# Two transformer layers on Trainium2: dividing and taking out a round's attention values for two head pairs at once

## The chip, the cores and the metric

The kernel runs on the 8 cores of one Trainium2 chip. Each core works on one sequence of 512 tokens, with no exchange between cores. The metric is the device time of the slowest core, in microseconds (us).

## The reference

The program is two transformer layers with a width of 128, each an attention block and a feed-forward block with layer norms. Only the second layer's attention matters here:

```python
qkv = jnp.einsum('btc,oc->bto', x, wqkv)          # 16 heads of 64
q, k, v = jnp.split(qkv, 3, axis=-1)
q = _rope(_rmsnorm(q, q_norm_w), cos, sin)
k = _rope(_rmsnorm(k, k_norm_w), cos, sin)
attn = jnp.einsum('bhtd,bhsd->bhts', q, k) * scale
attn = jnp.where(causal, attn, -jnp.inf)
attn = jax.nn.softmax(attn, axis=-1)
out = jnp.einsum('bhts,bhsd->bhtd', attn, v)
return jnp.einsum('bte,ce->btc', out, wo)
```

After it come a residual with a layer norm, a router that picks two of eight experts a token, the experts (a gated GELU block), and the last layer norm.

## The kernel before, in words

The order of every engine's work is written out by hand; engines wait for each other by semaphores that count up.

**Rounds.** The second attention goes in 8 rounds. Round r is query half c = r // 4 (256 of the 512 tokens) and head quad r % 4, that is, four heads as two head pairs u = 0 and u = 1. Half 1 attends to both halves of the keys, so the rounds 4 to 7 have four pieces of scores where the rounds 0 to 3 have two. The loops over s on each engine are a software pipeline: at one s an engine works on several rounds, projections of a later one, rotation and splitting into a high and a low bf16 part of the next, row maxima of the next, exponentials of another, values of an earlier one.

**The values.** On PE (TensorE) `values1(r, u)` multiplies the exponentials with the values of one head pair. It writes 260 columns of PSUM bank 4 + u: for two heads and two token tiles, 64 columns of sums and in a 65th the softmax denominator. In each s, `values1(r, 1)` comes first, then a projection (`project`) and a transposition (`turn_part`) of later rounds where there are such, then `values1(r, 0)`. Each raises the semaphore pv1 by one. Before it writes, it waits for ao_done to be at least 2r - u, so `values1(r, 1)` waits for 2r - 1 and `values1(r, 0)` for 2r.

**Taking them out.** On VectorE (DVE) `attention_rows(r, u)` waits for pv1, takes the reciprocal of the pair's denominators (line 1702) and multiplies the values with it into the buffer ao (line 1703, an alias of region2 and shown as region in the trace). It raises ao_done by one. The helper `step` adds a wait for the instruction's own end. In VectorE's loop the two calls for round s - 1 follow the low parts of the exponentials (`low_weights`, line 1694) of round s; behind them stand the low parts of the values (line 1676) and of the keys and queries (`low_part`, line 1669), row maxima (`unit_max`, line 1687), another low part of the exponentials and the cosine product (line 1641). The last round's calls stand behind the loop, ahead of the router's maximum `top(0)` (lines 1813, 1814).

**Who else waits for ao_done.** `rows1(r, 0)` on PE, which writes row scores to banks 4 and 5 for the maxima, waits for 2(r - 2). `turn_chunks(k)`, which transposes chunk k of ao, waits for 2k + 2; ScalarE (ACT) copies the chunk out (`take_chunk`, line 703), and `output(k)` on PE projects it. `turn_chunks(7)` and `output(7)` are done when the first two expert pieces have been issued. ScalarE's order there is: the router's exponential (line 765), a table load, the first GELU (line 779), the copy of chunk 7.

**The experts.** `up(k)` and `down(m)` on PE, the GELU on ScalarE, the gated product on VectorE (line 1896), low parts on GpSimd (POOL, line 504), with a ring of four PSUM banks. GpSimd also splits the weights of the experts into a high and a low part (line 373) while the last rounds run. VectorE normalises the first half's rows for it (line 1408).

All matmuls issued through the helper `mm` have line 803.

Of the kernel before, what the change touches and what calls it, by code (L numbers as in the profile page):

```python
# [15 lines left out]
ALU = mybir.AluOpType  # L16
# [3 lines left out]
P = 128  # L20
# [3 lines left out]
HD0, HD1 = D // H, 64  # L24
# [26 lines left out]
HT = T // 2  # L51
HS = S // 2
QUADS = PAIRS // 2
ROUNDS = 2 * QUADS
# [30 lines left out]
def build(nc, ins, out):  # L85
    ctx = ExitStack()
    with ctx:  # L87
        def sb(name, shape, dt=F32):
            return ctx.enter_context(nc.sbuf_tensor(name, shape, dt))
# [5 lines left out]
        c = {}  # L95
# [98 lines left out]
        r1 = sb("r1", [P, 2, T])  # L194
# [4 lines left out]
        ao = region2[:, 0:4096].rearrange("p (t n) -> p t n", t=T)  # L199
# [17 lines left out]
        ps = ctx.enter_context(nc.psum_tensor("ps", [P, 8, 512], F32))  # L217
# [50 lines left out]
        def masked_keys(h):  # L268

            g, hh = divmod(h, G0)  # L270
            return km[:, h, :], ks[:, g, :], hmask[:, hh:hh + 1]
# [6 lines left out]
        def round_at(s, ahead):  # L278

            return [s + ahead] if 0 <= s + ahead < ROUNDS else []  # L280
# [19 lines left out]
        def half(c):  # L300
            return slice(HT * c, HT * c + HT)
# [1072 lines left out]
        def _(dve):  # L1374
            steps, norms = [0], [0]

            def step(i):

                steps[0] += 1
                i.then_inc(dve_step, 1)  # L1380
                dve.wait_ge(dve_step, steps[0])
# [122 lines left out]
            for hh in range(G0):  # L1504
                dst, src, m = masked_keys(hh)
# [139 lines left out]
            def key_cosines(r):  # L1645
                dve.wait_ge(b_copied, 2 * r + 2)
                if r:
                    dve.wait_ge(b_zn, 2 * r)
                dve.tensor_tensor(heads_of(rot1[1]), heads_of(bank(tile_bank(r, 1))),
                                  csq[:, 1, 0, half(r // QUADS)].unsqueeze(2).to_broadcast([P, HT, 4, HD1]), ALU.mult)\  # L1650
                    .then_inc(b_tk, 1)

            def add_parts(r, a):
                dve.wait_ge((b_t1, b_tk)[a], r + 1)
                dve.wait_ge(b_t2, 2 * r + a + 1)
                dve.tensor_tensor(rot1[a], rot1[a], rot2[a], ALU.add).then_inc(b_z, 1)

            def sum_squares(p, a):
                n = 2 * p + a
                dve.wait_ge(b_sq, n + 1)  # L1660
                if n >= 2:
                    dve.wait_ge(b_rinv, n - 1)
                dve.tensor_reduce(ve1[:, a, :], sq[a].rearrange("p (k d) -> p k d", d=HD1), X, ALU.add).then_inc(b_red, 1)

            def low_part(r, a):
                c, quad = divmod(r, QUADS)
                dve.wait_ge(b_hi, 2 * r + a + 1)
                q = qk1[:, 2 * quad:2 * quad + 2, a, :, HS * c:HS * c + HS]
                dve.tensor_tensor(q[:, :, 1], bank(7).rearrange("p (g s) -> p g s", g=2), q[:, :, 0], ALU.subtract)\
                    .then_inc(b_lo, 1)  # L1670

            def low_values(r):
                c, quad = divmod(r, QUADS)
                dve.wait_ge(v1_hi, r + 1)
                v = v1[:, half(c), 4 * quad:4 * quad + 4, :, 0:HD1]
                dve.tensor_tensor(v[:, :, :, 1], heads_of(bank(tile_bank(r, 2))), v[:, :, :, 0], ALU.subtract)\
                    .then_inc(v1_lo, 1)

            def unit_max(r, m):
                c = r // QUADS  # L1680
                u, unit = divmod(m, len(ROW_UNITS[c]))
                dve.wait_ge(sr1, FIRST1[r] + m + 1)
                if m == 0 and r >= 2:
                    dve.wait_ge(nm_ps, r - 1)
                for qb, col in ROW_UNITS[c][unit]:
                    dst = mxw[:, r % 2, HT * u + qb - HT * c, :].rearrange("p (h d) -> p h d", h=2)
                    last = dve.tensor_reduce(dst[:, :, 0:1], ps[:, 4:6, col:col + (qb + 1) * P], X, ALU.max)  # L1687
                last.then_inc(mx1_done, 1)

            def low_weights(r, m):  # L1690
                i, w = FIRST1[r] + m, WIDTH1[PIECES1[r // QUADS][m][1]]
                dve.wait_ge(e1, 2 * i + 2)
                q = weights1(r, m).rearrange("p k (h s) -> p k h s", h=2)
                dve.tensor_tensor(q[:, 1], ps[:, slot1(i):slot1(i) + 2, 0:w], q[:, 0], ALU.subtract).then_inc(lo1, 1)  # L1694

            def attention_rows(r, u):

                c, pair = r // QUADS, 2 * (r % QUADS) + u
                dve.wait_ge(pv1, 2 * r + 2 - u)
                src = ps[:, 4 + u, 0:260].rearrange("p (h t d) -> p h t d", h=2, t=HT)  # L1700
                rec = r1[:, u, :].rearrange("p (h t) -> p h t", h=2)
                step(dve.reciprocal(rec, src[:, :, :, HD1]))
                dve.tensor_tensor(ao[:, half(c), pair * P:(pair + 1) * P].rearrange("p t (h d) -> p h t d", h=2),
                                  src[:, :, :, 0:HD1], rec.unsqueeze(3).to_broadcast([P, 2, HT, HD1]), ALU.mult)\
                    .then_inc(ao_done, 1)

            def stats(c, src):

                for t in range(HT):
                    last = dve.bn_stats(bst[:, HT * c + t, :], src(t))  # L1710
                step(last)
                for t in range(HT):
                    last = dve.bn_aggr(mv[:, HT * c + t, :], bst[:, HT * c + t, :])
                return last
# [21 lines left out]
            def normalise_row(t):  # L1736
                normalise(em, x, t).then_inc(em_ready, 1)

            def take_means1(c):
                dve.wait_ge(em_ready, HT * c + HT)  # L1740
                dve.tensor_tensor(x[:, half(c), :], x[:, half(c), :],
                                  means[:, half(c)].unsqueeze(2).to_broadcast([P, HT, D]), ALU.subtract)
# [6 lines left out]
            for s in range(-FILL - 1, ROUNDS):  # L1749
                last, now, rows, turn, new, ahead = (round_at(s, k) for k in range(-1, 5))  # L1750
                for r in new:
                    if r < FILL:
                        add_parts(r, 0)
                        key_cosines(r)
                    sum_squares(r, 1)
                    if r < FILL:
                        add_parts(r, 1)
                for r in now:
                    if COUNT1[r] > 2:
                        low_weights(r, 2)  # L1760
                        if s == ROUNDS - 1:
                            dve.wait_ge(root_act, 6)
                            normalise_row(0)
                            normalise_row(1)
                            take_means1(0)
                        low_weights(r, 3)
                for r in last:
                    attention_rows(r, 1)
                    attention_rows(r, 0)
                for r in new:  # L1770
                    low_values(r)
                for r in turn:
                    low_part(r, 1)
                    unit_max(r, 0)
                for r in rows:
                    low_weights(r, 0)
                    if r == ROUNDS - 1:
                        dve.wait_ge(y_ps, 3)
                        stats(0, y_rows).then_inc(var_ready, 1)
                for r in ahead:  # L1780
                    cosines(r)
                for r in turn:
                    unit_max(r, 1)
                for r in ahead:
                    sum_squares(r, 0)
                for r in rows:
                    if COUNT1[r] > 2:
                        low_weights(r, 1)
                        if r == ROUNDS - 1:
                            dve.wait_ge(root_act, 5)  # L1790
                            add_rows(0)
                            stats(0, x_rows(0)).then_inc(var_ready, 1)
                for r in turn:
                    if COUNT1[r] > 2:
                        unit_max(r, 2)
                for r in new:
                    low_part(r, 0)
                for r in turn:
                    if COUNT1[r] > 2:
                        unit_max(r, 3)  # L1800
                for r in rows:
                    if COUNT1[r] == 2:
                        low_weights(r, 1)
# [118 lines left out]
                                         op0=ALU.mult, op1=ALU.add).then_inc(final_ready, 1)  # L1922

            c_tri = c["tri"]
            attention_rows(ROUNDS - 1, 1)
            attention_rows(ROUNDS - 1, 0)
            top(0)
            probability_sum(0)
            inverse(0)
# [143 lines left out]
```

## Time and profile before

| | |
|---|---|
| median of 3 runs | 288.99 us (288.77 to 289.27) |
| profiled execution | 289.39 us |
| its span on the slowest core (core 2) | 287.6 us |
| spans of the 8 cores | 284.5 to 287.6 us |
| PE busy | 245.1 us (85%) |
| VectorE busy | 219.1 us (76%) |
| ScalarE busy | 176.6 us (61%) |
| GpSimd busy | 158.7 us (55%) |

The span goes from the first to the last instruction of one core; some 1.8 us of the execution's own time lie outside it. Busy shares are means over stages with different limits, so the stage has to be looked at by itself. The second attention's rounds lie between about 115 and 213 us, the experts behind them.

### The profile page before, as it was taken

The numbers are of one execution on the slowest core, as the hardware profiler recorded it, in microseconds if no ns is written. First come the engines' busy times: TensorE is split into PE (matmuls) and PEld (weight loads), VectorE is DVE, ScalarE is ACT, GpSimd is POOL, SyncE is SP. The second block draws the span as 40 slices with busy tenths as digits, with TensorE's granted clock in tenths as the row PEclk, the third lists the DMA queues.
The fourth block names the chain that finished last, engine by engine and source line by source line (L and its number), as shares of the span: only waits on it lengthen the run. The fifth ranks groups of instructions, "written<-read, shape, count | busy, mean of one in ns | idle before, by whom it ended". The sixth has DMA issues, their size and how long they took to land. (4 is left out here: it accounts for less than half of the span.)

```text
span 287.6 us, 7241 instructions; the slowest of 8 cores (284.5 to 287.6 us)
## 1 busy us (share of the span) xinstructions
PE 245.1 (85%) x2829; PEld 180.8 (63%) x2834; DVE 219.1 (76%) x568; ACT 176.6 (61%) x335; POOL 158.7 (55%) x146
## 2 busy tenths in 40 slices
PE   7798768999987777789978878988889999999992
PEld 2345545675434444567747547666888787999991
DVE  5596696549568699999998998665967974668565
ACT  2568934463341574999968777756645569566670
POOL 3244458940000295789999395766504664657662
PEclk9999995999999999999999999999999999999998
DMA  6999844043000000000000005655200000000000
GB/s 165 209 173 182 232 136 137 3 79 70 1 0 2 0 0 3 0 3 3 2 0 2 2 0 157 184 163 159 76 2 3 0 2 3 3 0 3 21 0 18
DMA packets 7489, 15.84 MB, mean 55 GB/s; under 512 B 2048, under 2 KB 4256, under 8 KB 7200
## 3 DMA queue, kind: packets, MB, share of 16 engines
q1 hardware_dynamic: 6320, 10.95, 13.4%
q0 software_dynamic: 432, 3.93, 8.2%
q10 hardware_dynamic: 704, 0.50, 0.7%
q8 instruction: 22, 0.36, 0.5%
q14 instruction: 11, 0.09, 0.1%
HBM read 19.05 MB, written 0.26 MB: 67 GB/s over the span
## 5 line engine op out<-in xcount | busy, mean ns | idle before, releaser
L803 PE MATMUL ps<-region 64*128 64x256 bf16 (+7 forms) x524 | 52.4, 266 | 11.5 <-DVE mxw L1687 6.4
L504 POOL TENSOR_TENSOR region<-stage,region 128x512 bf16<-128x512 f32 (+1 forms) x32 | 36.7, 1152 | 35.3 <-ACT region L773 35.3
L803 PE MATMUL ps<-xh,gu_b 128*128 128x256 bf16 x384 | 48.1, 273 | 0.8 <-DVE stage L1896 0.6
L803 PE MATMUL ps<-masks_b,ident_b 128*128 128x128 bf16 (+2 forms) x256 | 42.6, 284 | 6.2 <-DVE mv L1391 2.6
L803 PEld LDWEIGHTS ps<-region 64*128 64x128 bf16 (+3 forms) x524 | 28.9, 97 | 25.7 <-DVE mxw L1687 9.0
L1896 DVE TENSOR_TENSOR stage<-region,ps 128x256 f32<-128x256 f32 x64 | 26.4, 418 | 18.9 <-ACT region L779 18.0
L803 PEld LDWEIGHTS ps<-xh,gu_b 128*128 128x128 bf16 x384 | 36.0, 98 | 5.9 <-DVE stage L1896 2.4
L803 PEld LDWEIGHTS ps<-masks_b,ident_b 128*128 128x128 bf16 x261 | 19.9, 99 | 25.9 <-issue 12.3
L779 ACT ACTIVATE region<-ps 128x256 f32<-128x256 f32 x64 | 24.2, 384 | 16.2 <-PE ps L803 15.9
L1687 DVE TENSOR_REDUCE mxw<-ps 128x2 bf16<-128x512 f32 (+3 forms) x32 | 25.7, 824 | 4.4 <-PE ps L803 4.1
L456 POOL TENSOR_TENSOR stage<-gu_b,csq 128x256 f32<-128x256 f32 x16 | 12.0, 750 | 27.8 <-ACT gu_b L651 27.7
L803 PE MATMUL ps<-down_b,region 128*128 128x128 bf16 x384 | 26.4, 219 | 0.5 <-POOL region L504 0.5
L803 PEld LDWEIGHTS ps<-down_b,region 128*128 128x128 bf16 x384 | 23.8, 98 | 1.6 <-POOL region L504 0.9
L773 ACT CAST region<-stage 128x512 bf16<-128x512 f32 x31 | 19.0, 615 | 5.3 <-DVE stage L1896 5.2
L696 ACT ACTIVATE region<-ps 128x768 bf16<-128x768 f32 (+1 forms) x18 | 15.9, 883 | 10.3 <-PE ps L803 10.3
L803 PE MATMUL ps<-wqkv_b,xh 128*128 128x256 bf16 x144 | 19.4, 273 | 3.0 <-DVE gu_b L1641 1.7
L1468 DVE CUSTOM_DVE_ANT_0 ps<-ps,masks_b 128x256 f32<-128x256 f32 x48 | 19.0, 457 | 3.7 <-PE ps L803 3.7
L1694 DVE TENSOR_TENSOR region<-ps,region 128x768 bf16<-128x768 f32 (+1 forms) x18 | 18.7, 1039 | 3.5 <-ACT ps L697 3.4
L697 ACT ACTIVATE ps<-ps 128x768 f32<-128x768 f32 (+1 forms) x24 | 21.2, 885 | 0.0
L477 POOL TENSOR_TENSOR gu_b<-gu_b,rinv 128x512 f32<-128x512 f32 x16 | 16.7, 1041 | 8.0 <-issue 5.4
L394 POOL TENSOR_SCALAR region<-region,c_small 128x512 bf16<-128x512 bf16 x6 | 9.3, 1564 | 13.7 <-ACT region L544 13.7
L803 PEld LDWEIGHTS ps<-wqkv_b,xh 128*128 128x128 bf16 x144 | 12.7, 98 | 6.6 <-DVE gu_b L1641 2.7
(227 smaller groups left out, 519.6 us busy)
## 6 DMA issues: line engine op xcount, KB each, us to landing
gu_b<-in_gu POOLq DMA_DIRECT2D x1, 2048.0 KB, 23.5
first_w<-in_gu SPq DMA_DIRECT2D x4, 512.0 KB, 3.8
stage<-in_gu SPq DMA_DIRECT2D x4, 512.0 KB, 3.6
stage<-in_wqkv SPq DMA_DIRECT2D x2, 512.0 KB, 13.4
first_w<-in_down SPq DMA_DIRECT2D x2, 512.0 KB, 3.9
stage<-in_down SPq DMA_DIRECT2D x2, 512.0 KB, 4.2
down_b<-in_down POOLq DMA_DIRECT2D x1, 1024.0 KB, 9.4
wqkv_b<-in_wqkv POOLq DMA_DIRECT2D x1, 768.0 KB, 10.3
```

The lines of the kernel that those rows point to most:

```text
L456: pool.tensor_tensor(dst[:, :, :, 0:mid], src[:, :, :, mid:HD1], sines(0, mid), ALU.mult)
L477: pool.tensor_tensor(zn[p % 2][a].rearrange("p (k d) -> p k d", d=HD1), rot1[a].rearrange("p (k d) -> p k d", d=HD1), rinv[:, a, :].unsque ...
L504: pool.tensor_tensor(h1[:, m % 4, 1, part], h1f[:, m % 4, part], h1[:, m % 4, 0, part], ALU.subtract)\
L696: act.activation(dst, src, ACT.Exp, scale=SCALE1).then_inc(e1, 1)
L697: act.activation(src, src, ACT.Exp, scale=SCALE1).then_inc(e1, 1)
L773: act.copy(h1[:, n % 4, 0, :], h1f[:, n % 4, :]).then_inc(h1_hi, 1)
L779: act.activation(gact[:, k % RING, :], ps[:, k % RING, 0:256], ACT.Gelu).then_inc(gelu_done, 1)
L803: return pe.matmul(o, l, r, start=start, stop=stop, skip_group_check=True)
L1468: last = dve.tensor_tensor_reduce(scores, scores, mask_rows, 1.0, NEG, ALU.add, ALU.max, mxb[:, g, qb, 2 * half + hh:2 * half + hh + 1])
L1687: last = dve.tensor_reduce(dst[:, :, 0:1], ps[:, 4:6, col:col + (qb + 1) * P], X, ALU.max)
L1694: dve.tensor_tensor(q[:, 1], ps[:, slot1(i):slot1(i) + 2, 0:w], q[:, 0], ALU.subtract).then_inc(lo1, 1)
L1896: dve.tensor_tensor(h1f[:, n % 4, 256 * part:256 * part + 256], gact[:, k % RING, :], ps[:, k % RING, 256:512], ALU.mult).then_inc(h1_read ...
```

## The change

The two calls of `attention_rows` for a round become one. It waits for both pairs' values, takes the reciprocal of all 8 denominators from banks 4 and 5 in one instruction, multiplies the 512 values in one, and raises ao_done by 2 at its end. Nothing on another engine is changed.

```diff
-            def attention_rows(r, u):
-
-                c, pair = r // QUADS, 2 * (r % QUADS) + u
-                dve.wait_ge(pv1, 2 * r + 2 - u)
-                src = ps[:, 4 + u, 0:260].rearrange("p (h t d) -> p h t d", h=2, t=HT)
-                rec = r1[:, u, :].rearrange("p (h t) -> p h t", h=2)
+            def attention_rows(r):
+
+                c, quad = divmod(r, QUADS)
+                dve.wait_ge(pv1, 2 * r + 2)
+                src = ps[:, 4:6, 0:260].rearrange("p u (n d) -> p u n d", d=HD1 + 1)
+                rec = r1[:, :, :]
                 step(dve.reciprocal(rec, src[:, :, :, HD1]))
-                dve.tensor_tensor(ao[:, half(c), pair * P:(pair + 1) * P].rearrange("p t (h d) -> p h t d", h=2),
-                                  src[:, :, :, 0:HD1], rec.unsqueeze(3).to_broadcast([P, 2, HT, HD1]), ALU.mult)\
-                    .then_inc(ao_done, 1)
+                dst = ao[:, half(c), 256 * quad:256 * quad + 256].rearrange("p t (u h d) -> p u h t d", u=2, h=2)
+                dve.tensor_tensor(dst, src[:, :, :, 0:HD1].rearrange("p u (h t) d -> p u h t d", h=2),
+                                  rec.rearrange("p u (h t) -> p u h t", h=2).unsqueeze(4).to_broadcast([P, 2, 2, HT, HD1]),
+                                  ALU.mult).then_inc(ao_done, 2)
...
                 for r in last:
-                    attention_rows(r, 1)
-                    attention_rows(r, 0)
+                    attention_rows(r)
...
-            attention_rows(ROUNDS - 1, 1)
-            attention_rows(ROUNDS - 1, 0)
+            attention_rows(ROUNDS - 1)
```

## Rows read from the trace of the kernel before

**Rows 1.** Windows: busy us (count) by engine, granted clock, DMA share, GB/s.

```profile
130.00:140.00 10.00, 9.05 (x148) 7.22 (x146) 9.92 (x20) 9.41 (x20) 9.62 (x11) 1.00 0.01 2
220.00:288.00 68.00, 60.90 (x734) 54.93 (x732) 46.60 (x144) 41.03 (x95) 38.95 (x36) 0.99 0.02 5
```

**Rows 2.** VectorE's groups by form, 125 to 222 us; busy, mean ns, idle before.

```profile
L1694 DVE TENSOR_TENSOR region<-ps,region 128x768 bf16<-128x768 f32 x10 | 9.5, 949 | 1.1 <-ACT ps L697 1.1
...
L1703 DVE TENSOR_TENSOR region<-ps,r 128x256 f32<-128x256 f32 x16 | 6.8, 424 | 0.6
...
L1702 DVE RECIPROCAL r<-ps 128x4 f32<-128x4 f32 x16 | 2.8, 176 | 4.3 <-PE ps L803 4.3
```

**Rows 3.** Timeline of VectorE, rounds 0 to 3; start, duration, operation, idle before.

```profile
132.87 0.17 DVE L1702 RECIPROCAL r<-ps 128x4 f32<-128x4 f32 x1
133.07 0.42 DVE L1703 TENSOR_TENSOR region<-ps,r 128x256 f32<-128x256 f32 x1
133.41 0.17 DVE L1702 RECIPROCAL r<-ps 128x4 f32<-128x4 f32 x1
...
133.96 0.68 DVE L1676 TENSOR_TENSOR vmem<-ps,vmem 128x512 bf16<-128x512 f32 x1
...
136.09 0.95 DVE L1694 TENSOR_TENSOR region<-ps,region 128x768 bf16<-128x768 f32 x1
137.04 0.69 DVE L1641 TENSOR_TENSOR gu_b<-ps,csq 128x512 f32<-128x512 f32 x1
...
141.78 0.17 DVE L1702 RECIPROCAL r<-ps 128x4 f32<-128x4 f32 x1
...
153.31 0.18 DVE L1702 RECIPROCAL r<-ps 128x4 f32<-128x4 f32 x1 [0.70 <-PE ps L803]
...
153.87 0.68 DVE L1676 TENSOR_TENSOR vmem<-ps,vmem 128x512 bf16<-128x512 f32 x1
...
156.32 1.23 DVE L1694 TENSOR_TENSOR region<-ps,region 128x1024 bf16<-128x1024 f32 x1
...
167.58 0.68 DVE L1676 TENSOR_TENSOR vmem<-ps,vmem 128x512 bf16<-128x512 f32 x1
```

**Rows 4.** Timeline of PE: second pair's values, round 7's values, output projection.

```profile
132.63 0.72 PE L803 MATMUL ps<-vmem,region 128*128 128x65 bf16 x18
...
141.00 0.72 PE L803 MATMUL ps<-vmem,region 128*128 128x65 bf16 x18
...
166.15 0.73 PE L803 MATMUL ps<-vmem,region 128*128 128x65 bf16 x18 [0.82 <-ACT nmT L686]
...
209.12 0.35 PE L803 MATMUL ps<-vmem,stage 128*128 128x65 bf16 x6 [0.74 <-DVE region L1703]
...
215.78 1.16 PE L803 MATMUL ps<-c_wo,region 128*128 128x128 f32 x8 [0.28 <-ACT region L703]
```

**Rows 5.** Timeline of VectorE, rounds 4 to 7 and the router.

```profile
181.39 1.23 DVE L1687 TENSOR_REDUCE mxw<-ps 128x2 bf16<-128x1024 f32 x1 [0.87 <-PE ps L803]
...
198.21 1.23 DVE L1694 TENSOR_TENSOR region<-ps,region 128x1024 bf16<-128x1024 f32 x1 [2.38 <-ACT ps L697]
...
205.04 2.06 DVE L1408 TENSOR_SCALAR norm<-x,mv,rstd 128x128 f32<-128x128 f32 x2
...
208.55 0.42 DVE L1703 TENSOR_TENSOR region<-ps,r 128x256 f32<-128x256 f32 x1
...
212.93 0.16 DVE L1813 TENSOR_REDUCE r<-ps 128x2 f32<-128x16 f32 x1
```

**Rows 6.** Timeline of ScalarE (ACT) and GpSimd (POOL), three instructions.

```profile
155.27 1.02 ACT L697 ACTIVATE ps<-ps 128x1024 f32<-128x1024 f32 x1
...
204.62 2.13 POOL L373 TENSOR_TENSOR gu_b<-stage,gu_b 128x1024 bf16<-128x1024 f32 x1 [1.43 <-DMA stage<-in_gu]
...
213.34 0.21 ACT L765 ACTIVATE pr<-pr 128x16 f32<-128x16 f32 x1 [1.67 <-DVE pr L1814]
```

## Prediction, made before the changed kernel was run

> **What bounds the kernel now.** I read the windows of the span first. In the second layer's attention VectorE is busy 9.92 of 10 us while PE is busy 9.05 and the granted clock is 1.00; from 220 us on PE is busy 60.90 of 68 us and VectorE only 46.60 [rows 1]. So VectorE sets the pace of the early rounds, PE that of the mixture of experts (MoE) behind them, and what starts that stage later is paid in full.
>
> Then I read the groups by form: what do the touched instructions cost, and how often do they wait? The 16 reciprocals take 176 ns each and the 16 products of 128x256 take 424 ns; ahead of the reciprocals VectorE idled 4.3 us on PE [rows 2]. The idle time is the warning: the engine that is full arrives early at some of these steps. So I went through the timeline round by round, VectorE beside PE, and asked of each round which came last: VectorE itself, or the values of the pair that is computed second (u=0, bank 4)?
>
> In round 0 VectorE starts the first pair at 132.87, its product at 133.07, the second reciprocal at 133.41, and is free for the next work at 133.96 [rows 3]. PE computes the second pair from 132.63 to 132.63+0.72 = 133.35 [rows 4]. The first pair was thus worked off **while PE computed the second**, and no idle time shows only because both end at the same moment. Round 1 is the same picture: PE ends at 141.00+0.72 = 141.72 and the reciprocal starts at 141.78 [rows 3, 4]. In round 2 VectorE even waits 0.70 us for the second pair, until 153.31 [rows 3]. In round 3 PE ends at 166.15+0.73 = 166.88 [rows 4], and VectorE is through at 167.58 [rows 3].
>
> **The change, part by part.**
>
> Removed: one reciprocal and one product a round, eight of each. A reciprocal lets the next instruction start after 133.07-132.87 = 0.20 us, a product after 133.96-133.41-0.20 = 0.35 (its busy time 0.42 less some 0.08) [rows 3]. Two turns take 133.96-132.87 = 1.09 us.
>
> Added: a reciprocal of 8 elements and a product of 512. The trace has neither. The reciprocal is bounded by the one of 4 elements from below; with a slope of about 1.06 ns an element it is 4 ns more, so I take 0.20 again. The product's nearest row is the cosine product, also 512 f32 elements from PSUM times a broadcast operand: 0.69 us [rows 3], so the next one starts after about 0.60. From above I bound it with the 128x768 subtraction, which reads two banks as the new product does: 949 ns [rows 2]. Below 0.67 it will hardly be, as (949-424)/512 = 1.03 ns an element and 256 more elements give 424+263 = 0.69. I take 0.69. The merged turn is then 0.20+0.60 = 0.80, **0.29 us less VectorE time a round**, 2.3 us over eight.
>
> Moved: the first pair's turn now starts only when both pairs are there. In rounds 0 and 1 the second reciprocal starts 0.06 us behind PE's recorded end with VectorE busy until then; where it is waited for I take 0.04 (133.39 in round 0), and 0.22 in place of 0.20 from there to the product, as round 2's waited turn takes 153.87-153.31 = 0.56 where one not waited for takes 0.55 or less [rows 3]. Behind it on VectorE stand the low parts of the values and keys and the row maxima, for which PE waits. From the second pair's reciprocal to free, the turn took 0.56 us; now it takes 0.22+0.60 = 0.82, **0.26 us more wherever PE is last**. It is less only where VectorE arrives over 0.29 us after the second pair's end.
>
> By round, in the part that VectorE paces:
> - Round 0: 133.39+0.82 = 134.21 for 133.96, +0.25. The cosine product waits some 0.08 us for ScalarE (it starts at 137.04, 0.95 after the subtraction at 136.09 whose successor usually starts 0.87 behind it [rows 3]), and that gap is taken up: +0.16.
> - Round 1: +0.26; with rounding +0.25.
> - Round 2: +0.26. The subtraction at 156.32 was waiting for ScalarE, whose second exponential ended at 155.27+1.02 = 156.29 [rows 3, 6] and doesn't depend on this turn; it takes up 0.12: +0.14.
> - Round 3: 166.92+0.82 = 167.74 for 167.58: +0.15.
> - Round 4: +0.26 behind 179 us, but VectorE then idles 0.87 us for PE until 181.39, and PE has other work ahead of what needs this turn. Round 5: idle 2.38 us until 198.21 [rows 5]. Both 0. What covers them is this idle time; without it each costs 0.26.
>
> Sum of the rounds 0 to 3: 0.70 us. I found no other engine that would take it up: PE waits again and again for the row maxima and the subtractions, and so shifts with them.
>
> Round 6, just ahead of 208.55: both pairs lie ready, so VectorE itself gains 0.29. But PE's first value product of round 7 writes the bank of the first pair (u=1) and waits until the product has read it; the row says idle 0.74 for line 1703, start 209.12 [rows 4]. The product started at 208.55 and took 0.42 [rows 5]. Now one product of 0.69 must end, with ao_done raised by 2 at its end: PE starts **0.26 us later**. What VectorE gains serves the low part of the rows, which is not waited for at once.
>
> Round 7: PE's later end shifts the second pair by 0.26, and the merged turn adds 0.26. The router's maximum, at 212.93 [rows 5], comes 0.52 later. Queued behind it are ScalarE's exponential at 213.34 (idle 1.67 for it), a table load, the first GELU, the copy of the last chunk of the attention output, and PE's output projection at 215.78, which already waits 0.28 for that copy [rows 4, 6]. PE arrives 0.26 later itself, so the wait grows to 0.54 and PE is 0.52 late at the entry of the MoE. From there on it is full.
>
> DMAs: none is added or moved, no queue is passed. Sum: 0.70+0.52 = **1.22 us slower**. Against the profiled execution (289.39 us, span 287.6, 1.8 around it) that is 290.6; the median shown is 288.99, 0.4 lower, and my number is made against it: 290.2.
>
> **A rule against this sum.** The rows of this case give 0.29 us of VectorE time back in each round [rows 2, 3]. The Trainium skill, "VectorE: DVE Perf Modes", section "Rules for kernel authors", advises to minimise the number of chained VectorE operations, not the semaphores. By that rule alone rounds 0 to 3 would be worth about -1.2 us in place of +0.7.
>
> **The rivals.**
> - *Fewer operations win.* Place: rounds 0 to 3, where VectorE is 99% busy. Price: -0.29 a round. It decides once the second pair is ready less than 0.29 us behind VectorE's arrival, in round 0 before 133.16 instead of 133.35. For it: no idle time shows there, and PE's ends are modelled. Against it: round 2's wait, and reciprocals that start 0.06 us after PE's end in two rounds. With four rounds at -0.29 (-1.16) and a tail as light as a covered 0.26, the time is 289.0-1.2+0.3 = 288.1. Chance 0.06.
> - *The early losses are taken up* by waits that I did not see, and only the tail stays: 288.99+0.52 = 289.5; or rounds 0, 1 and 3 gain 0.29 while round 2 and the tail lose: -0.87+0.14+0.52 = -0.2, 288.8. Chance of the two together 0.14.
> - *The merged product is dearer*, at the upper bound of 0.95: +0.26 in rounds 0 to 3 and twice in the tail, 1.6 more: 291.8. Against it: the same element count costs 0.68 to 0.69 elsewhere. Chance 0.05.
> - *GpSimd's phase.* The two normalisations at 205.04 take 2.06 us for 256 elements in all, where a product of 256 takes 0.42, while GpSimd splits a weight chunk from 204.62 to 206.75 [rows 5, 6]. The change shifts both, not by quite the same amount. A meeting avoided or made on the slowest core may give or cost up to 1.6 us; as it's the slowest of eight, I expect little: part of the range, to both sides.
>
> **How the numbers follow.** Forecast, rounds 0 to 3 and tail: 290.2, chance 0.75. About 0.2% (0.6 us) is what a measurement of this kernel can tell from no change: 288.4 to 289.6. The lower end of the range takes in the case of the tail alone, 289.5, with a little of the phase; the upper adds the phase and a somewhat dearer product, 291.0. The forecast and most of its own spread lie over 289.6, and so does the dear product: slower 0.80. Of the 0.14, nearly all is within 0.2%, and a part of the forecast's spread: same 0.13. Faster 0.07, the rival and a lucky phase.
>
> **What the changed profile would show.** Eight reciprocals of 128x8, near 0.18 us, and eight products of 128x512, 0.69. In rounds 0 and 1 new idle time for PE of about 0.5 us ahead of the reciprocal, in round 2 some 1.3. PE's wait ahead of round 7's values grown from 0.74 to 1.0 and that of the output projection from 0.28 to 0.54. Distance from round 0's last turn to round 3's longer by about 0.5, and from round 6's product to the router's maximum by 0.5. Wrong I would be if the reciprocals of rounds 0 and 1 showed no idle time, or if VectorE's waits elsewhere shrank by what the turns lost.

## The result and the profile after

The changed kernel took 291.24 us (median of 10 executions), the kernel before 289.13 us beside it. Two executions of each fell in a slow state and are left out of the ratio, 1.0063, and its 95% interval, 1.0036 to 1.0090. The changed kernel is **slower by 1.8 us (1.0 to 2.6)**; against the 288.99 us that stood ahead of the prediction that is 290.8. The forecast was +1.2 us, 290.2, range 289.4 to 291.0.

The two instructions by form (VectorE, 125 to 224 us, slowest core, core 1; busy us, mean ns, idle before):

```profile
L1704 DVE TENSOR_TENSOR region<-ps,r 128x512 f32<-128x512 f32 x8 | 5.5, 692 | 0.8
L1702 DVE RECIPROCAL r<-ps 128x8 f32<-128x8 f32 x8 | 1.7, 207 | 8.3 <-PE ps L803 8.3
```

The product costs what was expected, 692 ns. The reciprocal's four more elements are not nearly free: 207 ns for 176 [rows 2]. And the idle time ahead of the reciprocals is 8.3 us in place of 4.3: two turns became one, and that one stands waiting. VectorE now does less (216.7 us busy over the span for 219.1) and the kernel takes longer.

VectorE's timeline in rounds 0 to 3:

```profile
132.75 0.68 DVE L1663 TENSOR_REDUCE ve<-first_w 128x8 f32<-128x512 f32 x1
133.87 0.21 DVE L1702 RECIPROCAL r<-ps 128x8 f32<-128x8 f32 x1 [0.44 <-PE ps L803]
134.18 0.69 DVE L1704 TENSOR_TENSOR region<-ps,r 128x512 f32<-128x512 f32 x1
134.79 0.68 DVE L1676 TENSOR_TENSOR vmem<-ps,vmem 128x512 bf16<-128x512 f32 x1
...
136.91 0.95 DVE L1694 TENSOR_TENSOR region<-ps,region 128x768 bf16<-128x768 f32 x1
137.78 0.68 DVE L1641 TENSOR_TENSOR gu_b<-ps,csq 128x512 f32<-128x512 f32 x1
...
142.37 0.21 DVE L1702 RECIPROCAL r<-ps 128x8 f32<-128x8 f32 x1 [0.33 <-PE ps L803]
...
154.27 0.21 DVE L1702 RECIPROCAL r<-ps 128x8 f32<-128x8 f32 x1 [1.24 <-PE ps L803]
...
168.10 0.21 DVE L1702 RECIPROCAL r<-ps 128x8 f32<-128x8 f32 x1 [0.34 <-PE ps L803]
```

Compare round 0 with [rows 3]: where the first pair's reciprocal and product stood, there is now 0.44 us of nothing, and the whole turn stands behind it. The second number to read is the distance from the reciprocal to its product, 134.18-133.87 = 0.31 us, where it was 0.20. So the turn, from its start to the next instruction, takes 0.92 us and not 0.82. The cosine product follows its predecessor after 0.87 us, not 0.95: the gap of 0.08 has been taken up, as forecast.

Rounds 4 to 7 and the router on VectorE:

```profile
182.79 1.23 DVE L1687 TENSOR_REDUCE mxw<-ps 128x2 bf16<-128x1024 f32 x1 [0.50 <-PE ps L803]
...
199.61 1.22 DVE L1694 TENSOR_TENSOR region<-ps,region 128x1024 bf16<-128x1024 f32 x1 [2.01 <-ACT ps L697]
...
209.40 0.20 DVE L1702 RECIPROCAL r<-ps 128x8 f32<-128x8 f32 x1
209.70 0.69 DVE L1704 TENSOR_TENSOR region<-ps,r 128x512 f32<-128x512 f32 x1
210.31 0.42 DVE L1748 TENSOR_TENSOR xh<-norm,xh 128x256 bf16<-128x256 f32 x1
...
213.79 0.21 DVE L1702 RECIPROCAL r<-ps 128x8 f32<-128x8 f32 x1 [3.07 <-PE ps L803]
214.10 0.69 DVE L1704 TENSOR_TENSOR region<-ps,r 128x512 f32<-128x512 f32 x1
214.71 0.16 DVE L1813 TENSOR_REDUCE r<-ps 128x2 f32<-128x16 f32 x1
```

The first two lines answer to the first two of [rows 5]: the idle times behind rounds 4 and 5 shrank from 0.87 to 0.50 and from 2.38 to 2.01, by 0.37 each. That is the price of the late turn, paid out of time that was idle anyway. In round 6 VectorE itself gains: 210.31-209.40 = 0.91 us for four instructions' work of 1.10.

PE's timeline: the second pair of round 0, round 7's values, the second expert piece, the output projection:

```profile
133.11 0.72 PE L803 MATMUL ps<-vmem,region 128*128 128x65 bf16 x18
...
210.54 0.35 PE L803 MATMUL ps<-vmem,stage 128*128 128x65 bf16 x6 [1.11 <-DVE region L1704]
...
216.10 0.82 PE L803 MATMUL ps<-xh,gu_b 128*128 128x256 bf16 x6
217.56 1.16 PE L803 MATMUL ps<-c_wo,region 128*128 128x128 f32 x8 [0.64 <-ACT region L703]
```

PE stood 0.74 us for round 6's product before and now 1.11; its wait for ScalarE's copy grew from 0.28 to 0.64 [rows 4]. Each grew by 0.36 to 0.37.

**All cores, stretch by stretch.** The traces hold every core, and the starts of the same instructions can be compared. Below are medians over the 8 cores, in us. A round's stretch goes from the sum of squares (line 1663, second one) ahead of its turn to that ahead of the next; round 3's ends at the last subtraction ahead of round 4's turn. The early stretch is the sum over the rounds 0 to 3.

| stretch | before | after | difference | forecast |
|---|---|---|---|---|
| round 0 | 8.37 | 8.60 | +0.23 | +0.16 |
| round 1 | 10.75 | 11.00 | +0.25 | +0.25 |
| round 2 | 11.74 | 11.96 | +0.22 | +0.14 |
| round 3 | 14.11 | 14.33 | +0.22 | +0.15 |
| rounds 4 and 5, to the batch-norm statistics | 22.11 | 22.11 | 0 | 0 |
| on to round 6's reciprocal | 8.01 | 8.46 | varies | "phase" |
| round 6's reciprocal to the router's maximum | 4.59 | 5.31 | +0.72 | +0.52 |
| router's maximum to the end | 74.66 | 74.65 | 0 | 0 |

Within one kernel the cores agree to 0.02 us in the early rounds, so this measure resolves what the times of whole executions can't. One row doesn't hold still: the way to round 6's reciprocal takes 6.65 to 8.99 us on the cores of the one profiled execution before (the last section says why). Without that row the change costs 0.92+0.72 = **1.64 us**; the measured 1.8 (1.0 to 2.6) agrees.

### The profile page after: what moved, and what is told of

It reads as the page before. It is cut to its first block and busy times, and to the rows that moved or that the text cites. A ratio compares the mean times of both kernels' runs of the same rounds, so it can differ in the third digit from the quotient of the medians.

```text
span 289.4 us, 7238 instructions; the slowest of 8 cores (286.4 to 289.4 us)
## 1 busy us (share of the span) xinstructions
PE 246.2 (85%) x2834; PEld 180.8 (62%) x2834; DVE 216.7 (75%) x552; ACT 176.9 (61%) x335; POOL 158.8 (55%) x146
## 5 line engine op out<-in xcount | busy, mean ns | idle before, releaser
L803 PE MATMUL ps<-masks_b,ident_b 128*128 128x128 bf16 (+2 forms) x261 | 43.6, 286 | 5.7 <-DVE mv L1391 2.6
```

Source lines behind the costliest of these rows:

```text
L803: return pe.matmul(o, l, r, start=start, stop=stop, skip_group_check=True)
```

## The experiments

Times are ratios to the kernel before, run beside the experiment on the same chip, with 95% intervals. Four experiments (two reciprocals, reciprocal twice, two products, and the last one) ran only once each, with a profile: they are read by their stretches alone. Stretches are medians over the cores, as above.

### Where is the loss? Merging in some rounds only

```diff
+            def attention(r):
+
+                if r in (0, 1, 2, 3):
+                    merged_rows(r)
+                else:
+                    attention_rows(r, 1)
+                    attention_rows(r, 0)
```

**Rounds 0 to 3.** 

> Merged turn in rounds 0 to 3 alone, two turns in rounds 4 to 7. Theory A (the merged turn begins only behind the second pair and its reciprocal is dearer; each place costs for itself): from round 0's sum of squares to round 4's last subtraction +0.92 us against before, as in the changed kernel; from round 6's first reciprocal to the router's maximum 4.59 us as before; time about +0.9 us, 0.3%. Rival B (the early shift is taken up later, and only the tail counts): early stretch longer too, but time within 0.1% of before. Rival C (phase against GpSimd's splitting makes the loss): time anywhere, with a longer stretch only between the first batch-norm statistics and round 6.

Ratio 1.0012 (0.9984 to 1.0041). Early stretch 45.89 us, +0.92; round 6 to the router's maximum 4.59. The time alone holds theory A (+0.3%) and rival B; the stretches hold only A: the early shift is there, and the stretches from round 4 on to the router (22.11, 4.59) and from there to the end (74.65) are not shorter, so nothing gives it back. Rival C's stretch did vary (8.30 for 8.01), but it isn't what grew by a fixed amount.

**Rounds 6 and 7** (the same edit with `r in (6, 7)`). 

> Merged turn in rounds 6 and 7 alone. Theory A: early stretch 44.97 us as before, round 6 to the router's maximum 5.31 us in place of 4.59, time about +0.7 us, 0.25%. Rival B: the whole of the loss, +1.8 us (0.6%). Rival C: no loss tied to this place, time within 0.1%.

Ratio 1.0027 (1.0002 to 1.0053). Early stretch 44.97, round 6 to the router's maximum 5.32, +0.73. A holds, B (the whole loss is here) is outside the interval. Rival C's 0.1% is just inside it; the stretch, 5.31 or 5.32 us on all eight cores, refutes it. The two parts make 0.92+0.73 = 1.65 us, the 1.64 of the whole change: **the places add up**.

**Rounds 4 and 5** (`r in (4, 5)`). 

> Merged turn in rounds 4 and 5 alone, where VectorE idled behind it. Theory A: the stretch over rounds 4 and 5 stays 22.11 us, idle time ahead of the next row maximum falls from 0.87 to 0.5 us, time within 0.1% of before. Rival (each merged turn costs its 0.36 us wherever it stands): +0.7 us, 0.25%.

Ratio 0.9997 (0.9971 to 1.0023), the stretch 22.11 us. VectorE's timeline shows the merged turn and the idle time that pays for it:

```profile
180.60 0.21 DVE L1713 RECIPROCAL r<-ps 128x8 f32<-128x8 f32 x1 [1.08 <-PE ps L803]
180.91 0.69 DVE L1715 TENSOR_TENSOR region<-ps,r 128x512 f32<-128x512 f32 x1
...
182.70 1.23 DVE L1687 TENSOR_REDUCE mxw<-ps 128x2 bf16<-128x1024 f32 x1 [0.50 <-PE ps L803]
```

A late turn costs nothing where idle time stands behind it.

### Is it the wait or the instructions?

```diff
-                dve.wait_ge(pv1, 2 * r + 2 - u)
+                dve.wait_ge(pv1, 2 * r + 2)
```

> Two turns as before, but both wait for both pairs; no instruction is merged. Theory A: the wait is the cause, and merging gives a part of it back. Behind the second pair stand 0.02+1.09 us in place of 0.56, so +0.55 us in rounds 0 to 2 less 0.1 and 0.1 of gaps, +0.45 in round 3: early stretch about +1.8 us; round 6 unchanged, round 7 +0.55; time about +2.3 us, 0.8%. Rival D (the merged instructions themselves are what costs, the wait does nothing): early stretch as before, time within 0.1%.

Ratio 1.0071 (1.0044 to 1.0098), 2.1 us. Early stretch 46.62 us, +1.65 (1.8 expected); round 6 to the router's maximum 5.13, +0.54. Together 2.19. VectorE in round 0:

```profile
135.13 0.18 DVE L1702 RECIPROCAL r<-ps 128x4 f32<-128x4 f32 x1 [0.44 <-PE ps L803]
135.35 0.42 DVE L1703 TENSOR_TENSOR region<-ps,r 128x256 f32<-128x256 f32 x1
135.69 0.17 DVE L1702 RECIPROCAL r<-ps 128x4 f32<-128x4 f32 x1
135.90 0.42 DVE L1703 TENSOR_TENSOR region<-ps,r 128x256 f32<-128x256 f32 x1
136.24 0.68 DVE L1676 TENSOR_TENSOR vmem<-ps,vmem 128x512 bf16<-128x512 f32 x1
```

**The wait alone costs more than the change** (2.19 us for 1.64 by the stretches; the intervals of the two ratios overlap): 1.11 us stand behind the second pair here. Merging the instructions gives back 0.19 of them (1.11 to 0.92), which is the real gain of the idea; the prediction had 0.29. The wait takes 0.55. Rival D is refuted.

### Why 0.31 us from the reciprocal to the product?

Two reciprocals of 4 elements, both behind the wait, and one product:

```diff
-                step(dve.reciprocal(rec, src[:, :, :, HD1]))
+                step(dve.reciprocal(r1[:, 1, :], src[:, 1, :, HD1]))
+                step(dve.reciprocal(r1[:, 0, :], src[:, 0, :, HD1]))
```

> The changed kernel with its reciprocal of 8 elements taken as two of 4, each from its own bank, both behind the wait; one product. Question: what makes 0.31 us from the merged reciprocal to its product, where 0.20 to 0.22 was seen before. If it belongs to the reciprocal (its elements, or its two banks), the distance from the second reciprocal to the product falls back to 0.20 us and its busy time to 0.17. If it belongs to the product (its longer pattern), the distance stays 0.31. Turn from the first reciprocal to the next work: 0.22+0.20+0.61 = 1.03 us by the first, 1.12 by the second; early stretch against the changed kernel +0.4 or +0.8 us.

```profile
132.99 0.18 DVE L1702 RECIPROCAL r<-ps 128x4 f32<-128x4 f32 x1 [0.44 <-PE ps L803]
133.21 0.18 DVE L1703 RECIPROCAL r<-ps 128x4 f32<-128x4 f32 x1
133.49 0.69 DVE L1705 TENSOR_TENSOR region<-ps,r 128x512 f32<-128x512 f32 x1
134.10 0.68 DVE L1676 TENSOR_TENSOR vmem<-ps,vmem 128x512 bf16<-128x512 f32 x1
```

The same reciprocal of 8 elements issued twice (the result is the same):

```diff
                 step(dve.reciprocal(rec, src[:, :, :, HD1]))
+                step(dve.reciprocal(rec, src[:, :, :, HD1]))
```

> The changed kernel with the same reciprocal of 8 elements issued twice, one behind the other. If the 0.31 us belongs to the reciprocal, the two start 0.31 us apart, and the second and the product again; if it belongs to the product, the two start about 0.24 us apart. Theory A for the time: everything behind the wait counts in full, so +0.31 us in each of the rounds 0 to 3 (early stretch 45.89+1.2 = 47.1 us) and +0.31 twice in the tail (5.31 to 5.9 us); rounds 4 and 5 with 22.11 us up to +0.1.

```profile
133.72 0.21 DVE L1702 RECIPROCAL r<-ps 128x8 f32<-128x8 f32 x1 [0.44 <-PE ps L803]
133.97 0.21 DVE L1703 RECIPROCAL r<-ps 128x8 f32<-128x8 f32 x1
134.28 0.69 DVE L1705 TENSOR_TENSOR region<-ps,r 128x512 f32<-128x512 f32 x1
```

And one reciprocal of 8 with two products of 256:

```diff
-                dst = ao[:, half(c), 256 * quad:256 * quad + 256].rearrange("p t (u h d) -> p u h t d", u=2, h=2)
-                dve.tensor_tensor(dst, src[:, :, :, 0:HD1].rearrange("p u (h t) d -> p u h t d", h=2),
...
+                for u in (1, 0):
+                    pair = 2 * quad + u
+                    dve.tensor_tensor(ao[:, half(c), pair * P:(pair + 1) * P].rearrange("p t (h d) -> p h t d", h=2),
+                                      src[:, u, :, 0:HD1].rearrange("p (h t) d -> p h t d", h=2),
...
+                                      .to_broadcast([P, 2, HT, HD1]), ALU.mult).then_inc(ao_done, 1)
```

> The changed kernel with its merged reciprocal, but two products of 256, the first pair's first, each raising ao_done by one. Theory A: round 6 frees the first pair's bank after 0.31+0.42 us, so of its 0.36 us only the dearer reciprocal's 0.1 stays; round 7 has 0.31+0.34+0.35 = 1.0 us in place of 0.56, +0.45; round 6 to the router's maximum 4.59+0.1+0.45 = 5.1 to 5.2 us. Early, the turn behind the wait is 1.0 in place of 0.92: early stretch 45.89+0.3 = 46.2 us. Rival (the wait of PE for the whole product is no cost): 5.31+0.07 = 5.4 us.

```profile
207.80 0.20 DVE L1702 RECIPROCAL r<-ps 128x8 f32<-128x8 f32 x1
208.03 0.76 DVE L1705 TENSOR_TENSOR region<-ps,r 128x256 f32<-128x256 f32 x2
208.60 0.35 PE L803 MATMUL ps<-vmem,stage 128*128 128x65 bf16 x6 [0.77 <-DVE region L1705]
```

Neither "the reciprocal" nor "the product" was the answer alone. Behind a reciprocal of 4 the next reciprocal starts after 0.22 us (133.21-132.99) and the merged product after 0.28; behind one of 8, the next reciprocal after 0.25 and the merged product after 0.31. In the run with two products, a product of one pair starts 0.24 us behind a reciprocal of 8 that had to wait and 0.23 behind one that had not (208.03-207.80); the merged product starts after 0.31 and 0.30. So, like for like, the merged product starts some 0.07 us later than a product of one pair or a reciprocal does. That isn't in any busy time; only start-to-start distances show it. What in the merged product causes it (its longer pattern, or a source across two banks) stays open.

The four more elements cost 0.02 to 0.03 us. Among reciprocals that had to wait, one of 4 elements takes 183 ns and one of 8 takes 208, some 6 ns an element (the means of 176 and 207 mix them with others that had not, which are some 10 ns shorter). The kernel before has the same slope elsewhere, in its groups by form over the whole span:

```profile
L1572 DVE RECIPROCAL rden<-rden 128x48 f32<-128x48 f32 x1 | 0.5, 453 | 0.0
...
L1572 DVE RECIPROCAL rden<-rden 128x16 f32<-128x16 f32 x1 | 0.3, 253 | 0.0
```

That is (453-253)/32 = 6.25 ns an element, where a product takes about 1.

The other numbers fit. Two reciprocals: early stretch 46.66 us, 0.77 over the changed kernel, 4 times 0.19; I had expected 0.4 or 0.8. Reciprocal twice: 46.88, or 0.99 more, 4 times the 0.25 that one more costs, and 5.80 for 5.31 in the tail: what stands behind the wait counts in full. I had expected 47.1 and 5.9, with 0.31 each. Two products: early stretch 45.87, the same as merged (46.2 expected): **merging the products gains nothing**, 0.07 later start against 0.06 of saved overhead; a turn takes 0.92 us with one product and with two. All of the 0.19 comes from taking one reciprocal, with the wait for its end, in place of two; no run parts the instruction from its wait. In the tail 4.97 us in place of 5.31 (5.1 to 5.2 expected, from a turn of 1.0 us that took 0.92; the rival's 5.4 is refuted): PE starts 208.60-207.80 = 0.80 us behind round 6's reciprocal, where it was 0.78 before and 1.14 in the changed kernel. What PE waited for in round 6 was the end of the merged product.

### Would the change win if both pairs were there?

```diff
                 for r in last:
                     values1(r, 1)
+                    if 0 <= r < QUADS:
+                        values1(r, 0)
...
                 for r in last:
-                    values1(r, 0)
+                    if r >= QUADS:
+                        values1(r, 0)
```

> The changed kernel, and PE computes the second pair's values right behind the first's in rounds 0 to 3, ahead of the projection and the transposition. Theory A: VectorE finds both pairs ready, its idle time ahead of the reciprocal goes from 0.44, 0.33, 1.24 and 0.34 us towards 0; the merged turn then gives VectorE 0.18 us a round. But the second pair needs bank 4 free, which ScalarE's copy of the maxima gives late, so PE would stand still instead, up to 1.2 us a round, and what it projects comes late. Early stretch between 44.3 us (all gained) and 49 us (all of PE's standing still counts); I expect over 45.9. Rival (fewer operations win as soon as both pairs are there): 44.3 us, 1.6 less than the changed kernel.

Ratio 1.0139 (1.0126 to 1.0152), early stretch 49.73 us, beyond the 49 that I had set as its upper end. Against the changed kernel the rounds 0 to 3 take 0.69, 0.59, 0.09 and 2.47 us more. PE, VectorE and ScalarE in round 0:

```profile
132.56 0.73 PE L803 MATMUL ps<-vmem,region 128*128 128x65 bf16 x18 [1.14 <-ACT nmT L686]
...
133.33 0.21 DVE L1705 RECIPROCAL r<-ps 128x8 f32<-128x8 f32 x1 [0.27 <-PE ps L803]
...
133.98 0.59 ACT L679 CAST vmem<-ps 128x512 bf16<-128x512 f32 x1 [1.47 <-PE ps L803]
...
134.60 0.69 DVE L1679 TENSOR_TENSOR vmem<-ps,vmem 128x512 bf16<-128x512 f32 x1 [0.27 <-ACT vmem L679]
```

PE stands 1.14 us for ScalarE's copy of the maxima out of bank 4, and the second pair comes hardly sooner: VectorE waits 0.27 us for it, not 0.44. The projection that used to fill this time comes late, then ScalarE's cast, then VectorE's low part. In round 2 VectorE's wait falls from 1.24 to 0.46 us, and the round is still no shorter (12.05 us for 11.96). The premise that the pairs could be had together is what fails: the order of the kernel before is laid around bank 4. So this run doesn't test the rival (fewer operations win once both are there) in rounds 0 to 3; that VectorE gains 0.19 us when both are there is seen in round 6.

### A version that beats both

The tail's waits were there before the change; the change only lengthened them. So I moved two steps of the kernel before, with two turns as they were:

```diff
-B_AT = {"turn": 0, "out": 1, "stats": 4,
+B_AT = {"turn": 0, "out": 2, "stats": 4,
...
                             normalise_row(1)
-                            take_means1(0)
...
                     attention_rows(r, 1)
                     attention_rows(r, 0)
+                    if r == ROUNDS - 2:
+                        take_means1(0)
```

> The kernel before (two turns), with two steps moved to make room where the change lost time in the tail: VectorE subtracts the means behind round 6's turns instead of ahead of the last subtraction, and PE projects the last chunk one expert piece later. Theory A (PE stands for round 6's product and then for ScalarE's copy): idle 0.74 us ahead of round 7's values falls by 0.35, idle 0.28 ahead of the output projection goes; together -0.6 us, 0.2%. Rival (those waits are hidden by something later): within 0.1% of before.

**Ratio 0.9955 (0.9939 to 0.9971): 1.3 us faster** than the kernel before. PE's timeline:

```profile
207.15 1.06 PE L803 MATMUL ps<-c_wo,region 128*128 128x128 f32 x8
208.05 0.35 PE L803 MATMUL ps<-vmem,stage 128*128 128x65 bf16 x6
...
213.61 1.47 PE L803 MATMUL ps<-xh,gu_b 128*128 128x256 bf16 x12
214.92 1.06 PE L803 MATMUL ps<-c_wo,region 128*128 128x128 f32 x8
215.82 3.44 PE L803 MATMUL ps<-xh,gu_b 128*128 128x256 bf16 x30
```

and in the kernel before, behind the output projection:

```profile
216.78 2.46 PE L803 MATMUL ps<-xh,gu_b 128*128 128x256 bf16 x21
```

No idle time stands ahead of round 7's values or of the output projection. I expected 0.6 us. From the router's maximum to the end it is 74.11 in place of 74.66, 0.55 and not 0.28: the recorded idle time undersold the gap, as it counts from a modelled end. By starts, the second expert piece at 214.69 would have let PE go on 0.66 us later, at 215.35 (as in this run from one piece to the next), and it went on at 215.78, 0.43 later [rows 4]. The other 0.1 lies behind the projection: the next piece follows it after 1.00 us (216.78-215.78) where it had stood for the copy, and after 0.90 here (215.82-214.92).

From the batch-norm statistics to the router's maximum the median fell from 12.60 to 11.82 us. Less the time of the means and of the two normalisations, which the last section explains, the way to round 6's reciprocal takes 5.12 us before and 4.66 to 4.71 here, on the cores where VectorE comes last: some 0.45 for the moved step. Those three instructions took 2.85 us before and 2.00 here (medians of one execution each), which is a luckier meeting with GpSimd's splits. Five of eight cores stand at 11.82 or 11.83, PE's own time, so VectorE's late arrival no longer reaches them. Added up, 0.55 and 0.45, the two moved steps explain about 1.0 of the 1.3 us (0.8 to 1.8); how much of the rest was luck isn't settled.

With that room, and the merged turn in rounds 6 and 7 again (one execution with a profile):

> The kernel with the two moved steps of the run before, and the merged turn in rounds 6 and 7. There, the copy of the last chunk ended 0.26 us before PE needed it. Theory A: round 6's part of the loss (0.36 us at PE's start) stays; of round 7's 0.36, the part that delays ScalarE's chain is covered by 0.26 us. So the stretch from round 6's first reciprocal to the router's maximum is 0.72 us longer than in that kernel where VectorE is last there, but from the router's maximum to the end it is shorter, 73.9 us in place of 74.13. Rival (round 7's loss goes by another way than ScalarE's copy): 74.13 us unchanged.

```profile
214.89 0.58 ACT L703 COPY region<-ps 128x512 f32<-128x512 f32 x1
...
215.52 1.16 PE L803 MATMUL ps<-c_wo,region 128*128 128x128 f32 x8
216.52 2.67 PE L803 MATMUL ps<-xh,gu_b 128*128 128x256 bf16 x23
```

From round 6's reciprocal to the router's maximum 5.31 us; from there to the end 73.98 in place of 74.11. Round 7's turn brings the router's maximum 0.36 us later, and 0.13 of that is made good behind it: 0.23 shows. It shows in two places. The copy ends at 215.47 and PE's projection follows at once, 215.52-208.50 = 7.02 us behind round 7's values, where it was 214.92-208.05 = 6.87 without the merged turn; and the next piece follows after 1.00 us (216.52-215.52) in place of 0.90. I had expected 73.9, with 0.26 covered; the rival, no change in this stretch, is refuted. (The 74.13 of the forecast is 74.11 when the end is read as finely as the starts.) Round 7's loss goes through ScalarE's copy.

## Why the prediction came out as it did

- **What bounds.** Right. VectorE's arrival against the second pair, round by round, decided it: in rounds 0 and 1, where no idle time showed before, 0.44 and 0.33 us appeared; "about 0.5" was said for both. By starts, round 0's wait is 133.87-132.75-0.60 = 0.52.
- **The size of the merged turn.** This is the term that was mis-sized. For the distance from reciprocal to product I took 0.20 us, or 0.22 behind a wait, and for four more elements a slope of 1.06 ns, which is a product's. Measured: 0.30 and 0.31, that is 0.02 to 0.03 more for the elements and 0.07 for the later start of the longer product. So VectorE's gain is 0.19 us a round, not 0.29, and a turn behind a wait costs 0.36 more, not 0.26. The bounds didn't hold it: above, I bounded the product alone, and the reciprocal from below only. The slope could have been read beforehand: that trace has no reciprocal of 8 elements, but it has those of 16 and 48. None of the rows that I read shows the later start.
- **Rounds 0 to 3.** +0.92 for +0.70. Four times 0.10 would have made 1.10; more gaps gave way than I had named. In round 1 ScalarE's and PE's chain didn't shift fully, so PE's second pair came 0.11 us nearer to VectorE's arrival (idle 0.33, not 0.44).
- **Rounds 4 and 5: nothing.** Right, by the idle times 0.50 and 2.01, and by the run with the merge there alone.
- **The tail.** Both links right, each 0.36 to 0.37 in place of 0.26; +0.72 for +0.52, carried unchanged through the experts (74.65 for 74.66).
- **The rivals.** Fewer operations winning: refuted in place, by the run with the wait alone (+1.65 early) against the merged one (+0.92): the merge gains, the wait loses three times as much. The Trainium skill, "VectorE: DVE Perf Modes", section "Rules for kernel authors", says of chained VectorE operations: "Don't try to fuse for perf — DRAIN happens regardless. Minimize op *count*, not sems". The runs agree with the first half for the products (0.92 us a turn with one or two), and with the second for the reciprocals (0.19 us less with one); taken as a forecast of the time it was refuted, +0.92 us in rounds 0 to 3 for the -1.2 that the prediction worked out by it. Losses taken up: refuted by the stretches. Dearer product: refuted, 692 ns. GpSimd's phase: real, see below. It doesn't follow the change: the row's median was 8.01 us before, 8.46 after, and 8.30, 7.97 and 8.83 with the merge in rounds 0 to 3, 6 and 7, 4 and 5.

## What to carry to other kernels

Merging two instructions merges their waits: before counting what one instruction less saves, look when each input becomes ready, and whether the first turn is now done in the shadow of the producer of the second. An engine that shows no idle time ahead of a step may still be just in time for it; compare its start with the producer's end. And count in start-to-start distances, both for an instruction's cost and for a wait: busy and idle columns left out 0.07 us of the merged turn and 0.15 of PE's wait for the copy.

## What was not expected of the hardware

- A reciprocal's price goes with its elements at some 6 ns each (183 ns for 4 and 208 for 8 behind a wait; 253 for 16, 453 for 48), where products take about 1 ns.
- The product of 4x2x64 elements starts some 0.07 us later behind a reciprocal than one of 2x2x64, in all eight rounds.
- Some VectorE instructions are held for as long as a GpSimd split of the weights runs. The subtraction's means of 128x2 elements took 0.15 to 1.83 us on the eight cores of the one execution before, and the two normalisations of 128x128 0.59 to 2.12 us together. On its slowest core:

```profile
201.07 2.12 POOL L373 TENSOR_TENSOR gu_b<-first_w,gu_b 128x1024 bf16<-128x1024 f32 x1 [0.18 <-DMA first_w<-in_gu]
...
201.40 1.81 DVE L1733 TENSOR_TENSOR means<-mv,rstd 128x2 f32<-128x2 f32 x1
```

The split ends at 203.19, the means at 203.21. It is so in every trace of this case (twelve kernels, eight cores each): 81 of the 96 means took longer than 0.17 us, and each of them ended 0.01 to 0.02 us after a split did; 81 of the 192 normalisations took longer than 0.36, and each of them ended 0.08 to 0.09 after a split. The others took 0.15 and 0.33 to 0.34 us. Batch-norm statistics and aggregates that started during a split kept their 0.27 to 0.30 and 0.15 to 0.18 us. So it is the end of the split that lets them go. No run took GpSimd's work away.
- These draws make the table's row of 6.65 to 8.99 us, and they are the noise against which a change of a few tenths is measured here. As the slowest of eight cores counts, a long draw is nearly always in the time.
